# Second attention of a two-layer network on one core: position values in four parts, first half of the product with v in its own block

### What does this kernel compute?

```python
def _L1_xattn_ref(query, key, value, pos_k, pos_v, mask, Wq, bq, Wk, bk, Wv, bv, Wo, bo):
    ...
    A = jnp.einsum('bhtd,bhsd->bhts', q, k)
    Brel = jnp.einsum('bhtd,tsd->bhts', q, pos_k)
    scores = (A + Brel) / math.sqrt(DK)
    neg = jnp.finfo(scores.dtype).min
    m = mask[:, None, :, :] == 0
    scores = jnp.where(m, neg, scores)
    attn = jax.nn.softmax(scores, axis=-1)
    attn = jnp.where(m, 0.0, attn)
    x = jnp.einsum('bhts,bhsd->bhtd', attn, v)
    x = x + jnp.einsum('bhts,tsd->bhtd', attn, pos_v)
    x = x.transpose(0, 2, 1, 3).reshape(b, -1, F)
    return x @ Wo.T + bo
...
x = x + _L1_xattn_ref(_layernorm(x, axis=-1), ctx_1024, ctx_1024, ...)
```

### Which lines change?

The position values of a block are made in four parts, each from 16 query positions of every sequence, as soon as the exponentials of its group are there: the first in the last group of the own block, the others in the first three groups of the next. They go to a PSUM bank of their own (`ps_p`). That bank is the one that held the transposed maxima; these now go to `ps_t`, where the transposed scores are, and the transposes of x go to `ps_z`. So the score transposes wait until the transposed maxima of the group before are copied out (`mt_copied`), where they waited for `max_done`. The first half of the product with v moves from index 2 of the next block to index 6 (the seventh group) of the own block. The order of positions in `pos` changes, so VectorE adds them at a stride of 4.

```diff
--- before.py
+++ after.py
@@ -1081,7 +1081,7 @@
         sem = lambda n: ctx.enter_context(nc.semaphore("c_" + n))
         bank = [ctx.enter_context(nc.psum_tensor(f"c_bank{i}", [P, 512], F32)) for i in range(8)]
 
-        ps_s, ps_t, ps_m, ps_o, ps_z = bank[0:4], bank[4], bank[5], bank[6], bank[7]
+        ps_s, ps_t, ps_p, ps_o, ps_z = bank[0:4], bank[4], bank[5], bank[6], bank[7]
 
         q_scratch = nc.dram_tensor("c_q_parts", [3, P, W], BF16).ap()
         k_scratch = nc.dram_tensor("c_k_parts", [3, P, 2 * W], BF16).ap()
@@ -1240,7 +1240,7 @@
 
                 def x_high(n):
                     act.wait_ge(m["xt_done"], n + 1)
-                    act.activation(xT_h[:], ps_t[:], ACT.Copy).then_inc(m["xT_hi"], 1)
+                    act.activation(xT_h[:], ps_z[:], ACT.Copy).then_inc(m["xT_hi"], 1)
 
                 def queries(n):
                     act.wait_ge(m["q_done"], n + 1)
@@ -1279,7 +1279,7 @@
                     act.wait_ge(m["pos_done"], n + 1)
                     if since(n, 1):
                         act.wait_ge(m["added"], 2 * n)
-                    act.activation(pos[:].rearrange("p t k b -> p (t k b)"), ps_z[:], ACT.Copy).then_inc(m["pos_ready"], 1)
+                    act.activation(pos[:].rearrange("p t k b -> p (t k b)"), ps_p[:], ACT.Copy).then_inc(m["pos_ready"], 1)
 
                 def denominators(n, half):
 
@@ -1381,7 +1381,7 @@
 
                 def x_low(n):
                     dve.wait_ge(m["xT_hi"], n + 1)
-                    dve.tensor_tensor(xT_l[:], ps_t[:], xT_h[:].bitcast(F32), ALU.subtract).then_inc(m["xT_lo"], 1)
+                    dve.tensor_tensor(xT_l[:], ps_z[:], xT_h[:].bitcast(F32), ALU.subtract).then_inc(m["xT_lo"], 1)
 
                 def first_part(n, i):
                     f = (q_f[:], k_f[:].rearrange("p b h s -> p (b h s)"))[i]
@@ -1410,7 +1410,7 @@
 
                 def copy_maxima(s, i):
                     dve.wait_ge(m["mt_done"], GROUPS * s + i + 1)
-                    dve.tensor_copy(max_t[0:4 * QB, i % 2, :], ps_m[0:4 * QB, 0:P]).then_inc(m["mt_copied"], 1)
+                    dve.tensor_copy(max_t[0:4 * QB, i % 2, :], ps_t[0:4 * QB, 0:P]).then_inc(m["mt_copied"], 1)
 
                 def add_positions(n, half):
 
@@ -1422,7 +1422,7 @@
                     for k in range(HP // 2):
                         out = ps_o[2 * (k % 2) * SQ:(2 * (k % 2) + 1) * SQ, :].rearrange("p (j b t) -> p j b t", j=2, t=S)
                         for u in range(S // QT):
-                            t = slice(u * QT, (u + 1) * QT)
+                            t = slice(u, S, S // QT)
                             ins = dve.tensor_tensor(att[k * SQ:(k + 1) * SQ, bs, t], out[:, k // 2, :, t],
                                                     pos[u * SQ:(u + 1) * SQ, :, k, bs].rearrange("p t b -> p b t"), ALU.add)
                     ins.then_inc(m["added"], 1)
@@ -1506,9 +1506,9 @@
                                 divide(s - 1)
 
                 def tail():
+                    copy_maxima(NS - 1, GROUPS - 2)
                     maxima(NS - 1, GROUPS - 1)
-                    for i in range(GROUPS - LAG, GROUPS):
-                        copy_maxima(NS - 1, i)
+                    copy_maxima(NS - 1, GROUPS - 1)
                     add_positions(NS - 1, 0)
                     add_positions(NS - 1, 1)
                     for i in range(4):
@@ -1549,17 +1549,15 @@
                     at = GROUPS * s + i
                     pe.wait_ge(m["s_copied"], at + 1)
                     if since(at, 1):
-                        pe.wait_ge(m["max_done"], at)
+                        pe.wait_ge(m["mt_copied"], at)
                     for c in range(QB):
                         ins = pe.transpose(ps_t[:, c * P:(c + 1) * P], sc[:, i % 2, c * P:(c + 1) * P], g.ident[:])
                     ins.then_inc(m["t_done"], 1)
 
                 def max_transpose(s, i):
                     at = GROUPS * s + i
-                    if since(at, 1):
-                        pe.wait_ge(m["mt_copied"], at)
                     pe.wait_ge(m["neg_ready"], at + 1)
-                    pe.matmul(ps_m[0:4 * QB, 0:P], neg_max[:, i % 2, :, :, :].rearrange("p i b h -> p (i b h)"), eye[:],
+                    pe.matmul(ps_t[0:4 * QB, 0:P], neg_max[:, i % 2, :, :, :].rearrange("p i b h -> p (i b h)"), eye[:],
                               start=True, stop=True).then_inc(m["mt_done"], 1)
 
                 def subtract_max(s, i):
@@ -1572,7 +1570,7 @@
                 def x_transposes(n):
                     pe.wait_ge(m["xn_ready"], n + 1)
                     for t in range(TPS):
-                        ins = pe.transpose(ps_t[:, t * P:(t + 1) * P], xn[:, t, :], g.ident[:])
+                        ins = pe.transpose(ps_z[:, t * P:(t + 1) * P], xn[:, t, :], g.ident[:])
                     ins.then_inc(m["xt_done"], 1)
 
                 def queries(n):
@@ -1593,18 +1591,22 @@
                                         skip_group_check=True)
                     ins.then_inc(m["v_done"], 1)
 
-                def position_values(n):
+                def position_values(n, q):
 
                     w = HP // 2 * BPS
-                    for j in range(QT):
+                    pe.wait_ge(m["bank_free"], 4 + GROUPS * n + GROUPS // 2 + q + 1)
+                    if q == 0 and since(n, 1):
+                        pe.wait_ge(m["pos_ready"], n)
+                    for j in range(QT // 4 * q, QT // 4 * (q + 1)):
                         for i in range(2):
-                            for u in range(S // QT):
-                                t = u * QT + j
+                            for u in range(4):
+                                t = 4 * j + u
                                 at = (2 * t + 1 - i) * DP
-                                ins = pe.matmul(ps_z[u * SQ:(u + 1) * SQ, j * w:(j + 1) * w], posv[:, at:at + 2 * DP],
+                                ins = pe.matmul(ps_p[u * SQ:(u + 1) * SQ, j * w:(j + 1) * w], posv[:, at:at + 2 * DP],
                                                 prob[:, i::2, :, t, :], start=j == 0 and i == 0, stop=i == 1,
                                                 skip_group_check=True)
-                    ins.then_inc(m["pos_done"], 1)
+                    if q == 3:
+                        ins.then_inc(m["pos_done"], 1)
 
                 def attend(n, half):
 
@@ -1633,11 +1635,16 @@
                 x_transposes(0)
                 queries(0)
 
-                def all_weights(n):
-
+                def first_half(n):
+                    pe.wait_ge(m["bank_free"], 4 + GROUPS * n + GROUPS // 2)
+                    pe.wait_ge(m["v_ready"], n + 1)
+                    if since(n, 1):
+                        pe.wait_ge(m["added"], 2 * n)
+                        pe.wait_ge(m["den_ready"], 2 * n)
+                    attend(n, 0)
+
+                def second_half(n):
                     pe.wait_ge(m["bank_free"], 4 + GROUPS * (n + 1))
-
-                def second_half(n):
                     pe.wait_ge(m["added"], 2 * n + 1)
                     pe.wait_ge(m["den_ready"], 2 * n + 1)
                     attend(n, 1)
@@ -1653,62 +1660,51 @@
                         for group in behind(s, i, 2, first):
                             max_transpose(*group)
                         position_scores(s, par, i)
-                        if not last and i == LAG + 1:
-                            pe.wait_ge(m["xT_lo"], s + 2)
                         for group in behind(s, i, 1, first):
                             score_transposes(*group)
-                        if not last:
-                            if i == 1:
-                                if first:
-                                    pe.wait_ge(m["q_ready"], 1)
-                                else:
-                                    pe.wait_ge(m["res_done"], s)
-                                keys(s + 1)
-                        if not first and i == LAG:
-                            all_weights(n)
-                            attend(n, 0)
-                            if last:
+                        if not last and i == 1:
+                            if first:
+                                pe.wait_ge(m["q_ready"], 1)
+                            else:
                                 pe.wait_ge(m["res_done"], s)
-                            else:
-                                pe.wait_ge(m["k_ready"], s + 2)
-                            position_values(n)
+                            keys(s + 1)
+                        if not first and i < 3:
+                            position_values(n, i + 1)
                         if not last and i == LAG:
-                            pe.wait_ge(m["max_done"], GROUPS * s + LAG)
+                            pe.wait_ge(m["k_ready"], s + 2)
                             x_transposes(s + 1)
                         if i == LAG + 1:
                             if not last:
-                                if first:
```

(31 more changed lines are left out.)

### What does the profiler show before the change?

The page is one execution under the profiler, slowest core; times in us unless marked ns, Lnnn a source line. Parts: engine busy times, 40 slices in busy tenths (PEclk is TensorE's granted clock), DMA queues, the critical chain, the costliest instruction groups (busy, mean ns, idle before and its releaser), DMA issues. The chain is left out here.

```text
span 1794.0 us, 54592 instructions
## 1 busy us (share of the span) xinstructions
PE 1420.9 (79%) x20654; PEld 1177.7 (66%) x20655; DVE 1220.6 (68%) x3797; ACT 773.8 (43%) x1433; POOL 437.4 (24%) x453
## 2 busy tenths in 40 slices
PE   5999998378999915777777787777787669999998
PEld 3777776378998914666666666666676546666665
DVE  4777777546666634777868787867776576666665
ACT  2555555223333313444444444444444334554443
POOL 1355454730000033333333333323330000000000
PEclk9999999689999957888988888888899769999999
DMA  2222221362222156555555464545552033333333
GB/s 83 72 70 77 78 69 46 108 76 67 69 68 70 56 109 116 98 99 95 104 94 102 90 105 93 105 85 103 92 102 58 2 100 121 120 106 106 106 120 104
DMA packets 145537, 158.96 MB, mean 89 GB/s; under 512 B 16500, under 2 KB 99444, under 8 KB 145224
## 3 DMA queue, kind: packets, MB, share of 16 engines
q1 hardware_dynamic: 127656, 132.89, 32.6%
q0 software_dynamic: 9248, 19.25, 4.8%
q10 hardware_dynamic: 8448, 4.20, 0.8%
HBM read 112.80 MB, written 43.45 MB: 87 GB/s over the span
## 5 line engine op out<-in xcount | busy, mean ns | idle before, releaser
L1535 PEld LDWEIGHTS c_bank<-c_q_ops,c_k_ops 96*128 96x128 bf16 x4096 | 128.1, 99 | 57.3 <-issue 45.7
L2046 PE MATMUL d_bank<-d_prod,d_w_f 128*128 128x512 f32 x320 | 164.8, 598 | 0.0
L1426 DVE TENSOR_TENSOR c_att<-c_bank,c_pos 32x64 f32<-32x64 f32 x512 | 127.9, 250 | 46.5 <-PE c_bank L1616 21.1
L1535 PE MATMUL c_bank<-c_q_ops,c_k_ops 96*128 96x16 bf16 x4096 | 129.9, 180 | 34.8 <-issue 34.7
L1269 ACT ACTIVATE c_sc<-c_bank 128x512 f32<-128x512 f32 x128 | 76.4, 597 | 182.4 <-PE c_bank L1544 181.6
L971 PE MATMUL e_bank<-w_w,e_hT 128*128 x1152 | 141.9, 277 | 0.2 <-DVE e_hT L928 0.2
L928 DVE TENSOR_SCALAR e_hT<-e_bank,w_b 128x256 f32<-128x256 f32 x288 | 119.3, 477 | 32.5 <-PE e_bank L48 32.5
L1834 ACT ACTIVATE d_hid<-d_bank 128x512 f32<-128x512 f32 x160 | 93.9, 596 | 108.3 <-PE d_bank L48 106.3
L46 PE MATMUL d_bank<-d_xT_h,d_w_h 128*128 128x512 f32 x192 | 137.1, 714 | 0.0
L971 PEld LDWEIGHTS e_bank<-w_w,e_hT 128*128 128x128 f32 x1152 | 136.4, 194 | 0.6 <-issue 0.6
L350 POOL DMA_INDIRECT x_slots<-a_xr,a_slot_i x128 | 125.9, 984 | 36.9 <-issue 35.0
(11 more groups left out here) (343 smaller groups left out, 3595.1 us busy)
## 6 DMA issues: line engine op xcount, KB each, us to landing
d_gate_rows<-d_gate_parts SPq DMA_DIRECT2D x128, 256.0 KB, 5.5
c_k_ops<-c_k_parts SPq DMA_DIRECT2D x96, 256.0 KB
c_q_ops<-c_q_parts SPq DMA_DIRECT2D x96, 128.0 KB, 3.6
e_xs<-x_slots SPq DMA_DIRECT2D x72, 128.0 KB, 2.1
y_slots<-e_y SPq DMA_DIRECT2D x72, 128.0 KB, 1.8
c_k_parts<-c_k_p SPq DMA_DIRECT2D x16, 512.0 KB
a_ctx_f<-in_ctxT SPq DMA_DIRECT2D x16, 256.0 KB, 2.9
x<-in_x SPq DMA_DIRECT2D x16, 256.0 KB, 3.1
```

The source lines that it names most:

```text
L1426: ins = dve.tensor_tensor(att[k * SQ:(k + 1) * SQ, bs, t], out[:, k // 2, :, t], pos[u * SQ:(u + 1) * SQ, :, k, bs].rearrange("p t b -> p ...
L1535: pe.matmul(out[:, b // 2, h, :, b % 2], k_ops[:, par, h, bb * 2 * S:(bb + 1) * 2 * S], q_ops[:, par, h, bb // 2, t0:t0 + QT, bb % 2], sta ...
L2046: pe.matmul(ps_out[par][:], w_f[:, at:at + D], prod[:, b, :], start=u == 0, stop=u == UNITS - 1).then_inc(m["prod_free"], 1)
```

### How fast was the old version?

| what | value |
|---|---|
| median of 3 runs | 1810.46 us (1806.95 to 1813.45) |
| the profiled execution's own time | 1795.95 us |
| its span in the trace | 1794.0 us |
| busy: TensorE matmul / VectorE / ScalarE / GpSimd | 1420.9 / 1220.6 / 773.8 / 437.4 us |
| granted TensorE clock, mean | 0.907 |
| second attention, 704 to 1450 us: TensorE / VectorE busy | 550.73 / 550.37 us |

### What did the forecast say?

VectorE (36.5 us busy) and TensorE (35.1) were taken to bound different groups of each 44 us block. A loss of 7.3 us a block, less about 5 in the tail, gave about 1915, taken as 1905 for overlapping waits; range 1835 to 1945.

### What happened to the run time?

The edit cost 5.8% of the run time.

The changed kernel took 1913.14 us (median of 4 runs, 1911.72 to 1915.88), beside 1808.7 us for the kernel before in the same comparison (4 runs, 1804.45 to 1813.45). The ratio is 1.058, with a 95% interval of 1.056 to 1.060. It is slower, and the time is 8 us from the forecast of 1905 us and inside the range.

What follows compares the result with a forecast made beforehand.

Steps and rivals of the forecast that it cites:

- TensorE's third group is off the path: Third group of a block: VectorE bounds it, TensorE still waits 2.08 us for x, so removing TensorE's work gives little.
- the wait behind the copy up to the fifth group: Second, third and fifth group: VectorE idles 0.9 us each; fourth: 2.6 us for query products and second half queued behind transposes.
- the price of the shared bank and of the moved work: Per block of the second attention: 5.3 us for score transposes waiting on maxima copies, 2 us for moved products.
- the tail: After the last block: about 5 us come back, as half of the product with v is already done.
- the moved work where TensorE is busy: Later stretch of a block: 2.12 us half and 0.75 us quarters, less about 1 us of fillable waiting, cost 2 us.

### Why was the prediction right in its time, and wrong in how it was made up?

**The main cause is the shared bank.** The score transposes and the transposed maxima use one PSUM bank in the changed kernel, so the transposes of a group can't start before VectorE has copied the maxima of the group before. With that one change made to the kernel before, and nothing else, the time went from 1807.15 to 1937.89 us (ratio 1.071, 1.066 to 1.075). The whole change has a ratio of 1.058 (1808.7 to 1913.14 us). So the rest of the change, taken together, did not add to the loss; it took 25 us off it. In the fourth group of the block that was read TensorE waits 3.65 us for a copy of 0.28 us, which stands in VectorE's program behind additions of 4.43 us. In the profile of the changed kernel the score transposes wait 124.7 us for the copies and VectorE's reductions 131.0 us for the transposes, where they waited 0.0 and 50.7 us before.

The Trainium skill, "PSUM — Partial Sum Buffer", section "PSUM bank collisions raise a hardware error", says that PSUM is to be guarded by semaphores by bank and quadrant of 32 partitions, not by address. The copy of the maxima reads 16 partitions and 128 columns, and the transposes write all 128 partitions of the same bank, so by that rule the wait can't be left out. The transposes also write the 128 columns that the copy reads. No run here took the guard away.

The steps below are measured by the starts of VectorE's reductions for the maxima, one in each of the eight groups of a block, as means over 13 blocks: a block took 46.67 us before and 54.89 after.

**Right for the two kernels compared: TensorE's third group is off the path.** The prediction held that VectorE bounds the third group (6.40 of 6.50 us busy) and that taking TensorE's work out of it gives little. With the first half of the product alone moved out of it, in the kernel before, the distance from the third group's reduction to the fourth's went from 15.38 to 15.11 us. In the changed kernel the half can even be put back there: the distance is 15.92 instead of 15.94 us, and TensorE still waits 67.0 us for x in 14 blocks. The slack was read too large, though. The one block that was read had TensorE waiting 2.08 us for x; over 13 blocks it was 1.06 us on average, and in five of them nothing.

**Right: the wait behind the copy up to the fifth group.** For the second and third group 0.9 us each was forecast, the time in which VectorE idles for the late transposes, and its reductions there came 0.80 and 0.81 us later. For the fourth group, where the query products and the second half of the product queue behind the late transposes, and the fifth, 2.6 + 0.9 = 3.5 us were forecast; the distances from the third group's reduction to the fourth's and on to the fifth's grew by 0.56 + 2.57 = 3.13 us.

**Left out: what queues in the fifth group.** The value products stand behind the late transposes there, as the queries do in the fourth. The prediction counted nothing for them, and the distance from the fifth group's reduction to the sixth's grew by 1.98 us (2.94 to 4.92). With queries and values issued ahead of the transposes this distance fell to 3.72 us, and the kernel from 1913.14 to 1895.71 us.

**Wrong: the price of the shared bank and of the moved work, taken one by one.** The prediction gave the shared bank 5.3 us a block, 80 us in all, and the moved work 2 us a block, 30 us in all. Measured by itself, the shared bank costs 131 us. The value products left out above are one part of the difference (1.97 us a block there too). The other is the step that TensorE's work of the third group is off the path, which fails in that kernel: with the bank alone shared, the distance from the third group's reduction to the fourth's grew from 15.38 to 19.02 us (15.94 in the changed kernel), and VectorE's wait for x went from 27.2 to 73.3 us over 14 blocks. The first half of the product, the position values and the transposes of x stand there behind the score transposes that now wait, but their own wait there is short, 0.4 us a block, and does not account for the delay. TensorE's 256 products of position values in a row have a gap in which it waits for nothing that the profile shows, and this gap went from 2.57 to 5.27 us a block. By my estimate from these two numbers it is some 40 us of the 131 (2.7 us in 15 blocks). Why it grew is not shown.

Work taken out of that group then pays. With the half moved as well the kernel took 1885.37 us, 52.5 less than with the bank alone, and the gap was 2.29 us; with the position values in four parts instead, 1899.71 us, 38.2 less, and there was no gap in the third group. Either of them is enough: both bring the third group to 15.7 to 15.9 us. The second to be made only costs, 27.8 us for the four parts behind the moved half and 13.4 us for the moved half behind the four parts. By that chain the change is 131 for the bank, 52.5 back for the half, 28 for the four parts: 106, the measured 104 to within the spread of the runs. That the forecast sum came so close was luck: an underrated loss and an overlooked gain offset each other.

**Right in size: the tail.** About 5 us were to come back where half of the product is already done; the stretch from the last reduction to the last residual shrank by 4.7 us, from 32.5 to 27.7. The reason given holds in part: with the half put back in the changed kernel the stretch is 29.3 us, so the half gave 1.6 us there and the four parts the rest; moved alone in the kernel before, it gave 3.5 us.

**Close: the moved work where TensorE is busy.** For the moved half and the quarters 2 us a block were counted. In the changed kernel the distance from the seventh group's reduction to the eighth's grew by 1.82 us (2.81 to 4.63), and 7.69 us at the boundary to the next block became 7.07; with 0.30 us more from the sixth to the seventh, that is 1.5 us a block. With the half alone moved, and nothing shared, the kernel was even faster, 1794.6 us beside 1807.15 (ratio 0.992, 0.990 to 0.995): the block stayed at 46.7 us, and the tail was 3.5 us shorter. TensorE had stood idle for 3.5 us at that boundary in the kernel before, and did so for 1.7 us with the half moved. Some 9 us of that gain stay unexplained.

### What carries over to other kernels?

A bank that two short steps share is priced by the program order of the engine that frees it, not by the length of the steps: a copy of 0.28 us that stands behind 4.4 us of additions holds up everything behind the waiting instruction on the other engine. Before two uses are put in one bank, look in the trace how far the one that will wait now runs ahead of the one that frees it (here 0.5 to 3.4 us in four groups of eight, from the start of the transposes to the start of the copy), and at what stands behind it in program order. And slack that a trace shows holds only for that program, and slack of one block only for that block: a term called off the path has to be looked at again over many blocks, and with the change's own waits in place.

### What did the hardware show?

- The clock of TensorE took back part of a reordering. In the fourth group of one block of the changed kernel it waited 3.65 us, the transposes and the three query products after it ran at a granted clock of 0.50, and the second half behind them took 2.45 us at 0.84. With the query products run ahead of the wait, the second half itself ran at 0.50 and took 3.68 us, where the same 64 products take 2.12 us at 1.00. Over 13 blocks the second half went from 2.91 to 3.60 us. The Trainium skill, "TensorE: Matmul & The Clock Gate", section "Part 1: The HAM clock gate", names these two states, 1.2 and 2.4 GHz, and says that the engine falls to the lower one after idling; the trace agrees, with 0.50 behind the wait of 3.65 us.
- Gaps in TensorE's stream of position values with no wait that the profile shows were 39.4 us in the second attention before, 78.6 us with the shared bank alone, 38.0 us with the shared bank and the half moved, and 2.5 us with the values in four parts, all of it in the tail. No run here tells what fills them.
